# First attention: scores by pairs of 64-row matmuls, one exponential for each key tile, and maxima reduced bank by bank

### What does this kernel compute?

```python
def _attn(q, k, v):
    s = jnp.einsum('bhqd,bhkd->bhqk', q, k) * SCALE
    p = jax.nn.softmax(s, axis=-1)
    return jnp.einsum('bhqk,bhkd->bhqd', p, v)
```

### Which lines change?

The two halves stay, but each score matmul takes only 64 of the 128 rows (four heads) and 224 columns; the upper and lower 64 rows write two different banks. Twelve matmuls make a tile where six did. One exponential covers both banks, 128 by 896. Its two score buffers are of two banks each, so a bank is taken from the maxima: these now have three single banks in a ring, their matmuls take 64 rows, alternating between the lower and upper 64 (PAIRS), and DVE reduces 512 columns at a time where it reduced 1024. The groups of maxima are spread otherwise over the steps.

```diff
@@ -1559,10 +1559,12 @@
 
     rows = lambda j: P if j < NK - 1 else KR0
     CHUNKS = [(0, CHUNK), (CHUNK, 2 * CHUNK), (2 * CHUNK, SEQ0)]
-    BETWEEN = {6: (6, 7)}
-    BEHIND = {0: (0, 1), 2: (2, 3), 4: (4, 5), 8: (10, 11)}
-    LAST = {6: (8, 9)}
+    BETWEEN = {0: (0,), 2: (2,), 4: (5,), 6: (7,), 8: (10,)}
+    BEHIND = {0: (1,), 2: (3,), 4: (6,), 6: (8,), 8: (11,)}
+    LAST = {2: (4,), 6: (9,)}
     QP, PV = 2 * NQ, 2
+    PAIRS = (0, 2, 1, 3, 4, 6, 5, 7)
+    UB, QUAD = 3 * len(PAIRS), HALF // 2
     with ExitStack() as ctx:
         sb = lambda n, s, d=F32: ctx.enter_context(nc.sbuf_tensor(f"a0_{n}", s, d))
         two = lambda n, s, d=F32: [sb(f"{n}{i}", s, d) for i in range(2)]
@@ -1574,8 +1576,8 @@
         sel32, den1, sel = g.sel32, g.den1, sb("sel", [QP, 4, P], F32R)
         mpart, mcol, dm = sb("mpart", [QP, 3, 8]), sb("mcol", [QP, 8]), sb("dm", [QP, 8, QP], F32R)
         osum, rec = sb("osum", [P, 4 * NQ]), sb("rec", [P, 4 * NQ])
-        pre = [ctx.enter_context(nc.psum_tensor(f"a0_pre{i}", [P, 2, 512], F32)) for i in range(2)]
-        sc = [ctx.enter_context(nc.psum_tensor(f"a0_sc{i}", [P, 512], F32)) for i in range(3)]
+        pre = ctx.enter_context(nc.psum_tensor("a0_pre", [P, 3, 512], F32))
+        sc = [ctx.enter_context(nc.psum_tensor(f"a0_sc{i}", [P, 2, 512], F32)) for i in range(2)]
         ob = ctx.enter_context(nc.psum_tensor("a0_ob", [P, 512], F32))
         c_in, sel_set, ob_zero = g.c0_in, N("sel_set"), N("ob_zero")
         k_high, k_low, qh_built, ql_built = N("k_high"), N("k_low"), N("qh_built"), N("ql_built")
@@ -1620,7 +1622,7 @@
         @block.tensor
         def _(pe):
             def maxima(b, i, group):
-                chunk, pairs = group // 4, (2 * (group % 4), 2 * (group % 4) + 1)
+                chunk = group // 4
                 lo, hi = CHUNKS[chunk]
                 if group == 0:
                     pe.wait_ge(qh_built, 2 * b + 2)
@@ -1628,26 +1630,28 @@
                         pe.wait_ge(qm_ready, 2 * b)
                 if group == 1 and later(b - 2):
                     pe.wait_ge(rec_ready, b - 2)
-                if group >= 2:
-                    pe.wait_ge(pre_max, 12 * b + group - 1)
+                if group >= 1:
+                    pe.wait_ge(pre_max, UB * b + 2 * group - 1)
                 if group % 4 == 0:
                     pe.wait_ge(k_high, 3 * b + chunk + 1)
-                for n, pair in enumerate(pairs):
-                    half, r = pair // 4, pair % 4
-                    mm = pe.matmul(pre[group % 2][0:QP, n, 0:hi - lo], QH[i][32 * r:32 * r + 32, half, r * QP:(r + 1) * QP],
-                                   kh[i][32 * r:32 * r + 32, half, lo:hi], start=True, stop=True)
-                mm.then_inc(pre_psum, 1)
+                for n in range(2):
+                    unit = 2 * group + n
+                    half, r = PAIRS[unit % 8] // 4, PAIRS[unit % 8] % 4
+                    quad = slice(64 * (r // 2), 64 * (r // 2) + 64)
+                    pe.matmul(pre[0:QP, unit % 3, 0:hi - lo], QH[i][quad, half, r * QP:(r + 1) * QP],
+                              kh[i][quad, half, lo:hi], start=True, stop=True).then_inc(pre_psum, 1)
 
             def max_rows(b):
                 pe.wait_ge(dm_ready, b + 1)
                 for half in range(2):
                     for r in range(4):
-                        mm = pe.matmul(pre[0][:, half, r * QP:(r + 1) * QP], sel[:, r, :], dm[:, 4 * half + r, :],
+                        mm = pe.matmul(pre[:, half, r * QP:(r + 1) * QP], sel[:, r, :], dm[:, 4 * half + r, :],
                                        start=(r == 0), stop=(r == 3), skip_group_check=True)
                     mm.then_inc(mrow, 1)
 
             def prob(h, j):
-                return pr[:, j % 4, h // 8, (h % 8) * NQ:(h % 8 + 1) * NQ]
+                at = h // 8 * QUAD + h % 4 * NQ
+                return pr[:, j % 4, h // 4 % 2, at:at + NQ]
 
             def scores(b, i, j):
                 n, t = rows(j), NK * b + j
@@ -1655,18 +1659,21 @@
                     pe.wait_ge(ql_built, 2 * b + 2)
                     pe.wait_ge(k_low, 3 * b + 3)
                 high, low = [m[i][:, :, j * P:j * P + n] for m in (kh, kl)]
+                if later(t - 1):
+                    pe.wait_ge(p_ready, t - 1)
                 for half in range(2):
                     if j == 0:
                         pe.wait_ge(qm_ready, 2 * b + half + 1)
-                    if later(2 * t + half - 2):
-                        pe.wait_ge(p_ready, 2 * t + half - 2)
-                    dst = sc[(2 * j + half) % 3][0:n, 0:HALF]
-                    pe.matmul(dst, high[:, half], QM[i][:, half, :], start=True, stop=False)
-                    pe.matmul(dst, high[:, half], QL[i][:, half, :], start=False, stop=False)
-                    pe.matmul(dst, low[:, half], QM[i][:, half, :], start=False, stop=True).then_inc(s_ready, 1)
+                    for k, (keys, queries) in enumerate(((high, QM[i]), (high, QL[i]), (low, QM[i]))):
+                        for q in range(2):
+                            quad = slice(64 * q, 64 * q + 64)
+                            mm = pe.matmul(sc[j % 2][0:n, q, half * QUAD:(half + 1) * QUAD], keys[quad, half],
+                                           queries[quad, half, q * QUAD:(q + 1) * QUAD], start=(k == 0), stop=(k == 2))
+                mm.then_inc(s_ready, 1)
+
             def products(b, i, pair, j):
                 n, t = rows(j), NK * b + j
-                pe.wait_ge(p_ready, 2 * t + 2)
+                pe.wait_ge(p_ready, t + 1)
                 if j == 0:
                     pe.wait_ge(v_in[i], 16 * pair + 16)
                     if later(b):
@@ -1681,8 +1688,8 @@
             def denominators(b):
                 pe.wait_ge(o_copied, b + 1)
                 if held(b + 2):
-                    pe.wait_ge(pre_max, 12 * (b + 2) + 12)
-                pe.matmul(pre[1][:, 0, 0:4 * NQ], den1[:, :], osum[:, :], start=True, stop=True).then_inc(den_ready, 1)
+                    pe.wait_ge(pre_max, UB * (b + 2) + UB)
+                pe.matmul(pre[:, 2, 0:4 * NQ], den1[:, :], osum[:, :], start=True, stop=True).then_inc(den_ready, 1)
 
             pe.wait_ge(sel_set, 1)
             pe.wait_ge(c_in, 32)
@@ -1721,18 +1728,17 @@
                 lo, hi = CHUNKS[chunk]
                 act.wait_ge(kT_in, 16 * b + 16)
                 if chunk == 0 and later(b - 1):
-                    act.wait_ge(s_ready, 2 * NK * (b - 1))
+                    act.wait_ge(s_ready, NK * (b - 1))
                 act.activation(kh[i][:, :, lo:hi], kT[:, :, lo:hi], ACT.Copy).then_inc(k_high, 1)
 
             def step(p, i, pair):
                 for s in range(NK):
                     if held(p):
                         n, t = rows(s), NK * p + s
-                        for unit in range(2):
-                            act.wait_ge(s_ready, 2 * t + unit + 1)
-                            if unit == 0 and later(t - 3):
-                                act.wait_ge(p_used, t - 3)
-                            act.activation(pr[0:n, s % 4, unit, :], sc[(2 * s + unit) % 3][0:n, 0:HALF], ACT.Exp).then_inc(p_ready, 1)
+                        act.wait_ge(s_ready, t + 1)
+                        if later(t - 3):
+                            act.wait_ge(p_used, t - 3)
+                        act.activation(pr[0:n, s % 4, :, :], sc[s % 2][0:n, :, 0:HALF], ACT.Exp).then_inc(p_ready, 1)
                     if s < 3 and held(p + 1):
                         high(p + 1, 1 - i, s)
             run(act, step)
@@ -1793,10 +1799,12 @@
             dve.tensor_copy(sel[:, :, :], sel32[:, :, :]).then_inc(sel_set, 1)
 
             def maximum(b, group):
-                chunk, k = group // 4, 2 * (group % 4)
+                chunk = group // 4
                 lo, hi = CHUNKS[chunk]
-                dve.wait_ge(pre_psum, 12 * b + group + 1)
-                dve.tensor_reduce(mpart[:, chunk, k:k + 2], pre[group % 2][0:QP, :, 0:hi - lo], X, ALU.max).then_inc(pre_max, 1)
+                for unit in (2 * group, 2 * group + 1):
+                    k = PAIRS[unit % 8]
+                    dve.wait_ge(pre_psum, UB * b + unit + 1)
+                    dve.tensor_reduce(mpart[:, chunk, k:k + 1], pre[0:QP, unit % 3, 0:hi - lo], X, ALU.max).then_inc(pre_max, 1)
 
             def step(p, i, pair):
                 for s in range(0, NK, 2):
@@ -1810,7 +1818,7 @@
                             maximum(p + 1, group)
                     if s == NK - 2 and held(p + 1):
                         b = p + 1
-                        dve.wait_ge(pre_max, 12 * b + 12)
+                        dve.wait_ge(pre_max, UB * b + UB)
                         dve.tensor_reduce(mcol[:, :], mpart[:, :, :].rearrange("p c g -> p g c"), X, ALU.max)\
                             .then_inc(m_ready, 1)
                         dve.wait_ge(m_ready, b + 1)
@@ -1823,14 +1831,14 @@
                     if s == NK - 2 and held(p + 1):
                         b = p + 1
```

(8 more changed lines are left out.)

### Where does the old version spend its time?

How to read it: one execution, slowest core, us unless ns; L and a number is a source line. 1 busy time by engine, 2 the same in 40 slices (tenths; PEclk the granted TensorE clock), 3 DMA queues, 4 the chain that set the end, 5 groups by cost and what they waited for, 6 DMA issues and landing times. The chain is left out here.

```text
span 2312.2 us, 46885 instructions
## 1 busy us (share of the span) xinstructions
PE 2096.5 (91%) x16800; PEld 1711.6 (74%) x16800; DVE 1718.1 (74%) x2372; ACT 1261.7 (55%) x2322; POOL 1259.5 (54%) x1031
## 2 busy tenths in 40 slices
PE   6999999999999579999999786778999999999775
PEld 3887888788788357777777634557899999999763
DVE  5788888888888556666665333758899999999576
ACT  2788888888888216555555212573444444444432
POOL 0566666666666124443343032363898988889430
PEclk6999999999999669999999868888999999999888
DMA  3533323324323312333332053384222323221310
GB/s 95 158 142 115 124 117 139 124 95 161 124 96 136 142 58 100 139 140 117 117 117 87 16 206 93 114 204 167 107 85 108 111 92 114 85 106 44 148 41 16
DMA packets 115781, 260.19 MB, mean 113 GB/s; under 512 B 48001, under 2 KB 85282, under 8 KB 106514
## 3 DMA queue, kind: packets, MB, share of 16 engines
q1 hardware_dynamic: 111810, 247.05, 30.6%
q10 hardware_dynamic: 2304, 7.34, 0.8%
q0 software_dynamic: 1536, 3.94, 0.5%
HBM read 153.97 MB, written 108.28 MB: 113 GB/s over the span
## 5 line engine op out<-in xcount | busy, mean ns | idle before, releaser
L383 DVE TENSOR_REDUCE rk<-n_sq 128x1024 f32 (+2 forms) x384 | 465.7, 1213 | 123.2 <-ACT n_sq L331 120.4
L331 ACT ACTIVATE n_sq<-n_slot 128x1024 f32<-128x1024 f32 (+1 forms) x384 | 394.4, 1027 | 134.9 <-PE n_slot L291 125.7
L289 PE MATMUL n_slot<-n_wh,n_yh 128*128 128x512 f32 (+1 forms) x768 | 318.4, 415 | 2.0 <-PEq L482 2.0
L1735 ACT ACTIVATE a_pr<-a_sc 128x448 f32<-128x448 f32 (+1 forms) x384 | 205.4, 544 | 191.9 <-PE a_sc L1666 179.3
L1799 DVE TENSOR_REDUCE a_mpart<-a_pre 112x2 f32<-112x1024 f32 (+1 forms) x192 | 218.8, 1184 | 119.3 <-PE a_pre L1637 119.3
L291 PE MATMUL n_slot<-n_wh,n_yl 128*128 128x512 f32 (+1 forms) x768 | 303.3, 395 | 0.0
L290 PE MATMUL n_slot<-n_wl,n_yh 128*128 128x512 f32 (+1 forms) x768 | 301.7, 393 | 0.0
L1438 POOL TENSOR_TENSOR p_S<-p_S,a_mb 128x896 f32<-128x896 f32 x94 | 255.2, 2752 | 68.2 <-ACT a_mb L1483 68.2
L1438 POOL TENSOR_TENSOR a_S<-a_S,a_mb 128x896 f32<-128x896 f32 (+1 forms) x89 | 240.8, 2742 | 39.5 <-ACT a_mb L1483 39.5
L263 POOL TENSOR_TENSOR n_khat<-n_kb,n_rs 128x240 f32<-128x240 f32 x192 | 114.6, 597 | 234.6 <-DVE n_rs L398 234.6
L1496 ACT ACTIVATE p_S<-p_S 128x896 f32<-128x896 f32 x96 | 91.5, 953 | 161.2 <-POOL p_S L1438 158.0
(11 more groups left out here) (395 smaller groups left out, 4801.6 us busy)
## 6 DMA issues: line engine op xcount, KB each, us to landing
vdram<-n_v SPq DMA_DIRECT2D x16, 1632.0 KB, 5.3
a_v<-vdram SPq DMA_DIRECT2D x16, 1632.0 KB, 6.9
kTdram<-n_kT SPq DMA_DIRECT2D x16, 1484.0 KB, 5.0
a_kT<-kTdram SPq DMA_DIRECT2D x16, 1484.0 KB, 7.1
n_yT<-in_ctxT SPq DMA_DIRECT2D x16, 750.0 KB, 9.1
yhdram<-n_yh SPq DMA_DIRECT2D x16, 750.0 KB, 6.5
yldram<-n_yl SPq DMA_DIRECT2D x16, 750.0 KB, 8.6
a_yh<-yhdram SPq DMA_DIRECT2D x16, 750.0 KB, 4.2
```

The lines of the kernel that those rows point to most:

```text
L289: pe.matmul(dst, high, wh[:, cols], start=True, stop=False)
L331: act.activation(sq[0:n, w, :], slot[w][0:n, :], ACT.Square).then_inc(slot_free, 1)
L383: dve.tensor_reduce(g.rk[0:n, b, j, 8 * s:8 * s + 8], sq[0:n, (2 * j + s) % 3, :].rearrange("p (h d) -> p h d", h=8), X, ALU.add)\
L1735: act.activation(pr[0:n, s % 4, unit, :], sc[(2 * s + unit) % 3][0:n, 0:HALF], ACT.Exp).then_inc(p_ready, 1)
```

### What were the times without the change?

| what | us |
|---|---|
| median of three runs | 2315.67 (2314.57 to 2316.86) |
| span of the profiled execution | 2312.2 |
| score matmuls of the stage, first start and last start | 863.6 and 1280.9 |
| of the 100 us from 1000 to 1100: PE busy | 98.18 (granted clock 1.00) |
| PEld, DVE, ACT, POOL busy in the same 100 us | 76.53, 68.96, 58.80, 43.39 |
| PE, scores of two key tiles (start 1083.93 to next group's start 1086.57) | 2.64 |
| PE, products of two key tiles (1083.02 to 1083.93) | 0.91 |
| PE, four matmuls of maxima (1082.61 to 1083.02) | 0.41 |
| PE, rows of maxima and denominators, once a batch (1099.43 to 1100.90) | 1.47 |
| DVE beside the maxima, once a batch: dm 1.09, QM two of 0.58, rec 1.55, osum 0.38, mcol 0.18 | 4.36 |

### What was expected?

TensorE was taken as the bound, at about 26 us a batch; faster scores save 6 us, giving 20, but VectorE's 19.6 us and its ties make 22, so 4 us less, 64 us over 16 batches: 2252 us, range 2226 to 2284.

### Did it help?

New time over old: 0.9955, so close to no change.

The kernel after the change takes 2305.1 us (2303.66 to 2309.16, four runs) against 2316.27 us before, a ratio of 0.9955 with a 95% interval of 0.9941 to 0.9969. It is about 11 us faster, where 64 us were forecast. A few executions of some kernels ran in a slower state at a lower granted clock; times and ratios here leave them out.

A forecast was written before the change was run, and what follows sets the result against it.

The forecast's parts named there:

- the scores' part: TensorE's score matmuls: a tile falls from 1.23 to 0.72 us, 0.5 us less, 6 us a batch, which would give 20 us.
- VectorE with its ties to TensorE: VectorE and TensorE, both near 20 us and tied in order, were expected to make a batch 22 us.
- gains but isn't the limit: ScalarE's exponentials: one of about 0.93 us replaces two of 0.545, without ScalarE setting the time.
- a visit of 0.4 us: TensorE's matmuls of maxima: six visits a batch of about 0.4 us each in the sum for before.
- 0.12 us for a pair and 0.72 us for a tile: Score matmuls on TensorE: a pair in different rows runs at the pace of one full-height load of 128 columns.
- VectorE's 19.6 us: VectorE's batch: 24 reductions of about 0.63 us, 15.2 us, and 4.4 us beside them.
- an order that ties it to TensorE: Steps with three groups of maxima cost VectorE 3.9 us or more against TensorE's 3.2; VectorE's chain at batch end is serial.
- whose own part was put at 20 us: TensorE's batch after the change: about 26 us before, less 6 us from faster score tiles.
- The forecast's terms for a batch before: TensorE's batch of about 26 us: six steps of 2.64 us scores and 0.91 products, six maxima visits, 1.5 us once.
- The way I named to the slow side: Score pairs' two loads don't overlap: a pair costs 0.24 us, a tile 0.2 us more, time near 2355 us.
- The chances: Whole kernel: faster by over 0.2% 0.90, within 0.2% 0.04, slower by over 0.2% 0.06.

### Why was the prediction wrong?

The forecast was 2252 us (2226 to 2284), from the scores' part of each of 16 batches falling by 6 us and VectorE with its ties to TensorE taking 2 of them back. Measured were 2305 us. The direction was right, and the size was not: 11 us were won, not 64.

**The main cause is a wait of TensorE for ScalarE that the change makes.** The new tables put the first matmuls of the next batch's maxima between the first and the second score tile; before, they stood behind both. They need the high part of that batch's first keys, which ScalarE copies behind its first exponential; that exponential needs the first score tile. So TensorE stands for a whole exponential and a whole copy (0.92 and 1.05 us), about 2.13 us in each of 15 batches; before it was 0.44 us. The new place makes the smaller part of that growth: with the first group back behind both score tiles the wait is still 1.46 us, because faster scores leave TensorE less to do until the copy ends. Moving nothing but that copy ahead of the exponential brought 2305 us to 2257 us, which is inside the forecast range. My sum had a gap here: it named ScalarE only as an engine that "gains but isn't the limit" and gave the maxima a visit of 0.4 us wherever they stood. An engine that is busy for only 108 of 208 us still held TensorE up, because its result was asked for in the middle of TensorE's order. The diff showed the move and the trace before showed the small wait; I didn't follow what the group needs.

**The wait costs more than its length.** 15 waits of 2.13 us are 32 us, but 48 us came back. Behind 12 of the last 14 waits the granted clock of TensorE falls to 0.50, 1.2 GHz, for some microseconds (read in steps of 2 us; the first wait began at that level); in the kernel before it stays at 1.00 from 870 us to the end of the stage. From 917 to 1208 us it is 0.92 with the waits and 0.99 without. The Trainium skill (TensorE: Matmul & The Clock Gate, What's actually happening) says that the array's clock is gated by how busy it has been, with two levels, 1.2 and 2.4 GHz; the trace agrees in the levels and in the lower one following a wait, though not every wait. With the loads of keys and values cut to a twelfth in both kernels the same comparison is 2294 against 2243 us, 51 us, so the extra doesn't come from load traffic. There a batch with the wait and a full clock takes 24.0 us, one without the wait 21.66, and one with the wait and a stretch at the lower level 25.0 to 26.4.

**That score matmuls run side by side was right.** I forecast 0.12 us for a pair and 0.72 us for a tile; measured are 0.11 and 0.67 us. With the key copy moved, putting both matmuls of a pair in the same 64 rows makes a pair need 0.22 us and the kernel 2353 us in place of 2257. The Trainium skill (TensorE: Matmul & The Clock Gate, The mechanism) says that matmuls and weight loads in different row groups overlap; these runs agree.

**The length of a batch came out too, once the wait is gone, but partly by luck.** Forecast were 22 us, from VectorE's 19.6 us and an order that ties it to TensorE, whose own part was put at 20 us. With the copy moved and the loads cut, the batches measure 21.66 us, against about 26.35 before, and VectorE is busy for 19.1 us of each: its part of the sum holds, reductions of 0.63 us too (0.62 us of busy time each). The sum for TensorE doesn't. It kept six visits of the maxima at about 0.4 us, and the change makes twelve: in one such batch they hold TensorE for 4.0 us, and TensorE is busy for 20.6 us. How much of the last microsecond is TensorE's own work and how much the tie to VectorE stays open; letting each matmul of maxima wait for its own bank gave 9 us more. The price of the maxima shows when they are changed alone, with the old scores: the kernel then takes 2386 us, 70 more than before, of which the score pairs give 80 back. The forecast's terms for a batch before also add up to 25.2 us, 1.1 less than the 26.35 measured; that difference stood in no term.

**A smaller term was missing.** TensorE stops for 1.3 to 2.5 us in some batches, with no releaser, near the loads of keys and values. Cutting these loads gave 14 us with the key copy moved, and 11 us in the kernel as changed. That the stalls hang on the loads is shown; that they are instruction fetches is likely (each ends 2.1 to 2.4 us behind a packet of the instruction queue) and not shown. Loading in smaller bursts showed no clear gain.

In numbers: with neither wait nor full load traffic the kernel is 73 us below the kernel before (2316 to 2243 us); the load traffic takes 14 of them, the wait with its clock 48, and 11 are left. The kernel before was not run with its loads cut; its trace has no such stops, so I take these 14 us for a cost of the change, but that isn't measured.

The way I named to the slow side, weight loads of a pair that don't overlap, didn't happen. The chances were laid on the wrong question: whether the pairs run in parallel, not what new neighbours the reordered work gets and what it then waits for.

### What carries over to other kernels?

When a change moves a piece of work in one engine's order, list what that piece waits for and where the producer stands in its own order; a producer that is half idle can still be late. The same holds when a change makes the consumer faster: it reaches a slow producer earlier. A wait on TensorE should be priced with the clock after it: here 2.1 us cost 3.2 us (48 us over 15 batches). Here a buffer was taken away, and the order of its users had to be spread (with the old order the kernel took 2362 us in place of 2305), and a wait of each user for its own bank only gave 9 us.

### What did the runs show of the hardware?

- Program order didn't decide which matmuls ran together. With three matmuls of the lower 64 rows ahead of three of the upper 64, they still started in pairs of the same kind every 0.11 us by the records' start times, and the time was the same (2256 against 2257 us). The records don't name the rows, so that the two are of different sides is inferred.
- Two weight loads of 128 columns in different 64 rows take 0.19 us together, as long as one of 128 rows; two in the same 64 rows take 0.30 us.
- Halving the rows made nothing shorter by itself here: 64-row matmuls of 224 columns in the same rows start 0.11 us apart, half the columns in about half of the 0.205 us that one of 128 rows and 448 columns takes.
- A visit of two matmuls of maxima of 64 rows holds TensorE for 0.41 us from its start to the next group's when scores of 128 rows follow, as long as a visit of four of 32 rows did before.
- TensorE stopped for 1.3 to 2.5 us within series of products near loads; with the loads at a twelfth of their bytes none of these stops was left. Each ended 2.1 to 2.4 us behind a packet of 0.02 MB on the profile's instruction queue.
